# Roots of six norms on GpSimd with one power each, RMS norms tile by tile, in a macaron block on eight cores

## The chip, the cores and the metric

One Trainium2 chip, all eight cores. Each core runs the same program on its own share of the tokens; nothing is sent between cores. The metric is the time of the slowest core in microseconds (us). Before the change three runs took 264.14, 263.9 and 264.12 us, median 264.12.

## The reference

The input `x` holds 4 sequences of 256 tokens with 256 features, float32. Three blocks follow one another, each on a layer norm of `x` (epsilon 1e-5):

```
x = x + 0.5 * ffn(layernorm(x))    # attention layer with 16 heads of 128, then a mixture of experts
x = x + gla(layernorm(x))          # causal linear attention, 16 heads of 16
x = x + 0.5 * ffn(layernorm(x))    # the same ffn with the same weights
```

`ffn` is: an RMS norm, `q, k, v`, causal softmax, a product with `wo`, residual; then a second RMS norm, a softmax over 16 experts of which the 6 likeliest are kept, gated experts of 176 hidden columns each, one shared expert of 352, residual. `gla` is `q*cumsum(k*v) / (q*cumsum(k) + 1e-9)` with `elu(.)+1` on `q` and `k`, and a product with `W_out`. Each norm needs one reciprocal square root for each token.

## The kernel before

A core takes one tile of 128 tokens as its own (`OWN`, tile 1) and also computes the tile before it (tile 0, the past), whose keys and values the own tile needs in the second attention. The program runs through five parts: the first norm; attention layer 0 for both tiles (16 heads); the experts of layer 0 as 18 units (weight group, tile), ordered so that tile 0 ends first and its linear attention runs among the last units; then tile 1's linear attention and the third norm; attention layer 1 and the experts for the own tile alone.

Each engine has its instructions written out in program order, and semaphores alone join the engines. Products of float32 are made of a high and a low part: ScalarE rounds the high part of each weight piece (L526), GpSimd subtracts to get the low part (L457), and rounds some pieces itself (L452); PSUM results are split in the same way by ScalarE and VectorE (L515 and L744 for the transposed activations `hT`, L543 and L763 for `QK`, L535 and L752 for `V`). TensorE waits for a weight piece by `weight_ready`, which GpSimd raises piece by piece in one fixed order. Weight pieces come in through SP's queue, which waits for `weight_ready` before it reuses a place.

While TensorE has nothing to do it multiplies zeros (`keep_warm`, L1143, 512 columns each), a fixed number at each place in its program, so that such a filler also delays what stands behind it.

The reciprocal square roots before the change are made in two ways. VectorE's `rsqrt` makes them with seven instructions on one column, each of which waits for the one before (L394 variance scaled and shifted, L397 first guess, L400 square, L403, L406, L400 again, L409 result); two columns are interleaved. It is used for the first norms (`scales`, both tiles), the two RMS norms (`half_rstd`, L856), and both tiles of the linear attention (`g_rstd`). GpSimd's `root` does it with two instructions, a shift (L469) and a power of -0.5 (L472), for the third norm.

Four places matter for the change:

- The start. VectorE takes the statistics (L1012, L1015), makes both roots, then `shift` (L1018), from which ScalarE makes the own tile's `Z` (L642), and the past tile's `Z` (L730). TensorE transposes both (L1159), ScalarE and VectorE split them into `hT`, and `project_v`, `project_qk(0)`, `project_qk(1)` follow, which need weight pieces 0, 1 and 2. GpSimd works on the pieces 0 to 3 meanwhile.
- The end of attention, `rms_norm`. ScalarE makes `hT`, then the sums of squares of both tiles (L598), rounds two weight pieces (L526) and then waits for `rms_scaled` before `tanh` (L607). VectorE makes `half_rstd` for all tiles, then `rstd` and `up_scale` (L858, L859) and then `hidden` (L874, L881), whose result TensorE transposes (L1313).
- Tile 1's linear attention. VectorE centres `Z` (L936), does five steps of `rsqrt`, adds tile 0's output (L1005), makes `hT`, finishes the root; ScalarE's exponentials (L624) need it. Later two reciprocals (L989) stand ahead of two products (L995), which TensorE transposes (L1378) after eight fillers.
- The third norm, `past_norm` and `own_norm` on GpSimd.

## Time and profile before

| what | us |
|---|---|
| median of three runs | 264.12 |
| the profiled execution | 264.34 |
| its span on the slowest core (core 1) | 262.5 |
| spans of the other cores | 260.7 to 262.5 |
| TensorE busy | 252.4 (96% of the span) |
| VectorE busy | 197.8 (75%) |
| ScalarE busy | 157.5 (60%) |
| GpSimd busy | 170.2 (65%) |
| mean granted clock of the cores | 0.998 to 1.0 |

The span goes from the first to the last instruction of the core; the execution's own time has 1.8 us more around it. Busy time counts instructions on the engine, fillers included. A wait in a list of waits is idle time of an engine just before an instruction, put down to what released it. In a timeline a row gives the start, the duration, the engine and line, and in brackets the idle time before it with its releaser; rows marked x4 are four instructions merged, and overlapping ends are modelled.

### The profile page before, as it was taken

To read this page: it belongs to the slowest core of one execution; us is meant where nothing else is said; L and a number is where in the kernel's file an instruction comes from. 1 tells how busy PE (TensorE), PEld (TensorE's weight loads), DVE (VectorE), ACT (ScalarE), POOL (GpSimd) and SP (SyncE) were. 2 spreads that over 40 slices of the span, in tenths; PEclk is the share of its full clock that TensorE was granted. 3 is DMA by queue.
4 is the path that set the end of the run, shared out by engine and by line. 5 is a ranking of instruction groups with operands and counts; after the bars stand their busy time and mean duration, and the time that the engine had idled before them with its cause. 6 is when DMAs were issued, how large, how long until landed. Compare 5 with 4: busy or idle time off the path is not lost.

```text
span 262.5 us, 5571 instructions; the slowest of 8 cores (260.7 to 262.5 us)
## 1 busy us (share of the span) xinstructions
PE 252.4 (96%) x1852; PEld 231.0 (88%) x1852; DVE 197.8 (75%) x697; ACT 157.5 (60%) x404; POOL 170.2 (65%) x140
## 2 busy tenths in 40 slices
PE   8899999999998989999999999999999999999995
PEld 3589999999997779999999985588999999599994
DVE  3878888787877699455588988678988888488553
ACT  2479686878764566765447624246677776364551
POOL 2829899999955179999415823122999995066550
PEclk9999999999999999999999999999999999999999
DMA  5956658767354046787523450001646354223000
GB/s 153 289 174 136 168 157 237 170 197 166 104 157 150 31 120 164 189 213 202 157 84 80 122 123 0 2 0 40 145 151 160 110 133 150 84 85 95 2 0 20
DMA packets 15723, 32.29 MB, mean 123 GB/s; under 512 B 1744, under 2 KB 2384, under 8 KB 15696
## 3 DMA queue, kind: packets, MB, share of 16 engines
q1 hardware_dynamic: 15552, 31.74, 44.4%
q8 instruction: 15, 0.25, 0.4%
q10 hardware_dynamic: 144, 0.20, 0.2%
q14 instruction: 12, 0.10, 0.1%
HBM read 31.80 MB, written 0.13 MB: 122 GB/s over the span
## 4 chain that ended last, share of the span: by engine, by line
PE 62%; DVE 25%; ACT 8%; issue 2%; DMA 2%; POOL 1%; DVEq 0%; ACTq 0%
PE bank L1103 41%; PE bank L1250 5%; ACT bank L552 4%; PE bank L1206 4%; PE bank L1313 3%; DVE QK L763 3%; DVE work L798 3%; PE bank L1143 3%; DVE bank L781 2%; PE bank L1217 2%; DVE Vl L752 2%; DVE Cl L816 2%; PE bank L1120 2%; DVE work L881 2%; DMA front<-x_dram 2%
## 5 line engine op out<-in xcount | busy, mean ns | idle before, releaser
L457 POOL TENSOR_TENSOR ring_l<-raw,ring_h 128x512 fp32r<-128x512 f32 (+1 forms) x82 | 115.1, 1417 | 52.8 <-ACT ring_h L526 51.1
L526 ACT ACTIVATE ring_h<-raw 128x512 fp32r<-128x512 f32 (+1 forms) x67 | 45.3, 693 | 4.5 <-DMA raw<-att_dram 4.5
L1103 PE MATMUL bank<-ring_h,hT 128*128 128x256 f32 (+1 forms) x200 | 36.1, 301 | 0.0
L552 ACT ACTIVATE bank<-bank,nmax 128x256 f32<-128x256 f32 (+1 forms) x48 | 19.7, 410 | 25.8 <-DVE nmax L781 25.8
L874 DVE SCALAR_TENSOR_TENSOR work<-work,bank 128x192 f32<-128x192 f32 (+2 forms) x54 | 15.7, 332 | 20.3 <-ACT work L607 20.2
L1103 PEld LDWEIGHTS bank<-ring_h,hT 128*128 128x128 f32 x200 | 30.2, 189 | 0.2 <-DVE hT L744 0.2
L457 POOL TENSOR_TENSOR kept_l<-raw,kept_h 128x768 fp32r<-128x768 f32 (+3 forms) x18 | 29.7, 1660 | 0.8
L1103 PE MATMUL bank<-kept_h,hT 128*128 128x384 f32 (+3 forms) x144 | 28.2, 317 | 0.0
L1103 PE MATMUL bank<-hT,ring_h 128*128 128x256 f32 x192 | 28.1, 282 | 0.0
L1143 PE MATMUL bank<-zeros 128*128 128x512 bf16 x90 | 25.0, 410 | 1.2 <-DVE zeros L1008 1.2
L1206 PE MATMUL bank<-QK 128*128 128x128 f32 (+1 forms) x144 | 25.0, 298 | 0.2 <-DVE QK L771 0.2
L1103 PEld LDWEIGHTS bank<-hT,ring_h 128*128 128x128 f32 x192 | 25.1, 189 | 0.0
L1103 PEld LDWEIGHTS bank<-kept_h,hT 128*128 128x128 f32 x144 | 23.5, 188 | 0.0
L1103 PE MATMUL bank<-ring_l,hT 128*128 128x256 f32 (+1 forms) x100 | 22.3, 304 | 0.5 <-DVE Vl L752 0.4
L614 ACT ACTIVATE PT<-bank 128x384 fp32r<-128x384 f32 (+1 forms) x27 | 12.6, 466 | 16.9 <-PE bank L1313 16.7
L607 ACT ACTIVATE work<-bank,half_rstd 128x384 f32<-128x384 f32 (+2 forms) x27 | 14.8, 554 | 12.5 <-PE bank L1103 11.4
L763 DVE TENSOR_TENSOR QK<-bank,QK 128x512 fp32r<-128x512 f32 (+2 forms) x48 | 20.8, 460 | 2.1 <-ACT QK L543 2.1
L798 DVE TENSOR_SCALAR work<-bank,rinv 128x256 f32<-128x256 f32 (+1 forms) x48 | 19.6, 437 | 1.1
L781 DVE CUSTOM_DVE_ANT_0 bank<-bank,mask 128x256 f32<-128x256 f32 (+1 forms) x48 | 17.7, 396 | 2.7 <-PE bank L1206 2.5
L1206 PEld LDWEIGHTS bank<-QK 128*128 128x128 f32 x144 | 19.1, 190 | 0.6 <-DVE QK L771 0.4
L543 ACT ACTIVATE QK<-bank 128x512 fp32r<-128x512 f32 (+1 forms) x32 | 17.4, 544 | 3.7 <-PE bank L1103 3.6
L881 DVE SCALAR_TENSOR_TENSOR work<-bank,cw,work 128x176 f32<-128x176 f32 (+6 forms) x66 | 19.2, 343 | 0.3
(158 smaller groups left out, 603.4 us busy)
## 6 DMA issues: line engine op xcount, KB each, us to landing
raw<-att_dram SPq DMA_DIRECT2D x68, 256.0 KB, 3.4
raw<-gu_dram SPq DMA_DIRECT2D x18, 384.0 KB, 3.5
raw<-dn_dram SPq DMA_DIRECT2D x10, 384.0 KB, 3.2
raw<-gu_dram SPq DMA_DIRECT2D x4, 256.0 KB, 2.9
raw<-dn_dram SPq DMA_DIRECT2D x2, 256.0 KB, 4.2
raw<-gu_dram SPq DMA_DIRECT2D x1, 368.0 KB, 4.4
raw<-gu_dram SPq DMA_DIRECT2D x1, 352.0 KB, 6.5
front<-front_dram ACTq DMA_DIRECT2D x1, 194.0 KB, 4.1
```

Source lines behind the costliest of these rows:

```text
L457: nc.gpsimd.tensor_tensor(lo, raw_place(n), hi.bitcast(F32), ALU.subtract)\
L526: nc.scalar.activation(place(piece)[0], raw_place(n), ACT.Copy).then_inc(act_rounded, 1)
L543: nc.scalar.activation(QKh[:, 512 * (g % 2):512 * (g % 2) + qkn], qk_bank(g)[:, 0:qkn], ACT.Copy).then_inc(qk_hi, 1)
L552: last = nc.scalar.activation(score_bank(g)[:, a:b], score_bank(g)[:, a:b], ACT.Exp, bias=nmax[:, q:q + 1], scale=-1.0, accum_out=rsum[:, ...
L763: return v.tensor_tensor(QKl[:, a + o:a + o + n], qk_bank(g)[:, o:o + n], QKh[:, a + o:a + o + n].bitcast(F32), ALU.subtract)
L781: return v.tensor_tensor_reduce(out=score_bank(g)[:, a:b], in0=score_bank(g)[:, a:b], in1=added[:, a:b], scale=-SCALE, scalar=3.0e38, op0= ...
L798: last = v.tensor_scalar(probs[g % 2][:, a:b], score_bank(g)[:, a:b], rinv[:, q:q + 1], None, ALU.mult)
L874: made = [wrote(v.scalar_tensor_tensor(tanh_t[u % 2][:, o], tanh_t[u % 2][:, o], 1.0, gate_bank(u)[:, o], ALU.add, ALU.mult)) for o in halves]
L881: last = v.scalar_tensor_tensor(hid_t[u % 2][:, o], up_bank(u)[:, o], scale, tanh_t[u % 2][:, o], ALU.mult, ALU.mult)
L1103: last = nc.tensor.matmul(o, a, b, start=start and n == 0, stop=stop and n == len(hi + lo) - 1, skip_group_check=not (start and stop))
L1143: nc.tensor.matmul(idle[:, :], zeros[:, 0:P], zeros[:, :], start=True, stop=True)
L1206: last = nc.tensor.matmul(score_bank(g)[:, a:a + keys], part(qk, P * m, P)[q], part(qk, qn, keys)[k], start=n == 0, stop=q == 1, skip_grou ...
```

## The change

Four things are done at once.

1. The roots of the first norms (both tiles in one instruction of two columns), of both layers' RMS norms and of tile 1's linear attention are made by GpSimd with `root`: a shift and a power. VectorE hands over by a semaphore and waits for the result. Each root gets its own column of a new tile `shifted`, and GpSimd waits for its own shift. At the start GpSimd does the first roots ahead of weight piece 0. Tile 0's linear attention keeps its seven steps on VectorE.
2. The RMS norms go one tile at a time: ScalarE makes `hT` and squares of tile 0, then of tile 1; `tanh` of each tile waits for its own root and stands ahead of the weight roundings; VectorE makes `rstd` and `up_scale` for each tile in front of its use.
3. In tile 1's linear attention `hT_low` stands ahead of the addition of tile 0's output, and each half's reciprocal is followed at once by its product.
4. Fillers: 20 where 23 stood at the start, 3 where 5 stood and 4 where 8 stood in tile 1's linear attention.

VectorE at the start, before: behind the statistics (`mv`) stand fourteen steps of the roots.

```order
L1012 BN_STATS stats<-front 128x6 x2
L1015 BN_AGGR mv<-stats 128x2 x2
L394 TENSOR_SCALAR rv<-mv 128x1 x2
L397 TENSOR_SCALAR ry<-rv 128x1 x2
L400 TENSOR_SCALAR rt<-rv,ry 128x1 x2
L403 TENSOR_SCALAR rt<-rt 128x1 x2
L406 TENSOR_SCALAR ry<-rt,ry 128x1 x2
L400 TENSOR_SCALAR rt<-rv,ry 128x1 x2
L409 TENSOR_SCALAR scales<-rt,ry 128x1 x2
L1018 TENSOR_SCALAR shift<-mv,scales 128x1
L730 TENSOR_SCALAR Z<-front,mv,scales 128x256
```

The same place after; what follows `Z` is the root of the residual's norm, which both kernels make there.

```order
L1041 BN_STATS stats<-front 128x6 x2
L1044 BN_AGGR mv<-stats 128x2 x2
L1048 TENSOR_SCALAR shift<-mv,scales 128x1
L760 TENSOR_SCALAR Z<-front,mv,scales 128x256
L395 TENSOR_SCALAR rv<-mv 128x1 x2
```

Fourteen instructions are gone from the path between `mv` and `shift`. GpSimd at the start, after (`ring_h` and `ring_l` are the two parts of a weight piece in the ring of places):

```order
L512 MEMSET minus_half 128x2
L480 ISA
L480 TENSOR_SCALAR shifted<-mv 128x2
L481 TENSOR_TENSOR scales<-shifted,minus_half 128x2
L453 TENSOR_SCALAR ring_h<-raw 128x512
L458 TENSOR_TENSOR ring_l<-raw,ring_h 128x512 x2
L453 TENSOR_SCALAR ring_h<-raw 128x512
L458 TENSOR_TENSOR ring_l<-raw,ring_h 128x512 x7
```

Before, the row `L452 TENSOR_SCALAR ring_h` stood right behind the memset; now the two instructions of the roots stand ahead of it, and all weight pieces behind them.

ScalarE behind attention layer 0, before (`hT` four halves, `Z,ss` the squares, `work<-bank,half_rstd` the `tanh`):

```order
L515 ACTIVATE hT<-bank,front 128x128 x4
L598 ACTIVATE Z,ss<-Y 128x256 x2
L526 ACTIVATE ring_h<-raw 128x768 x2
L607 ACTIVATE work<-bank,half_rstd 128x352 x2
L659 ACTIVATE prob<-prob,rstd 128x16 x2
```

And after:

```order
L546 ACTIVATE hT<-bank,front 128x128 x2
L628 ACTIVATE Z,ss<-Y 128x256
L546 ACTIVATE hT<-bank,front 128x128 x2
L628 ACTIVATE Z,ss<-Y 128x256
L637 ACTIVATE work<-bank,half_rstd 128x352
L557 ACTIVATE ring_h<-raw 128x768
L637 ACTIVATE work<-bank,half_rstd 128x352
L557 ACTIVATE ring_h<-raw 128x768
```

Each tile's squares follow its `hT`, and the two weight pieces are rounded behind the `tanh` of each tile instead of ahead of both.

The diff, with context left out:

```diff
@@ -227,7 +227,7 @@
         rv, ry, rt = (sb(n, 2 * TILES) for n in ("rv", "ry", "rt"))
-        minus_half = sb("minus_half", TILES)
+        minus_half, shifted = sb("minus_half", TILES), sb("shifted", 8)
         zeros = sb("zeros", 512, BF16)
@@ -309,6 +309,7 @@
         own_stats, own_scale = sem("own_stats"), sem("own_scale")
+        first_stats, first_scales = sem("first_stats"), sem("first_scales")
         z_ready, zT_done, hT_hi, hT_ready = sem("z_ready"), sem("zT_done"), sem("hT_hi"), sem("hT_ready")
@@ -463,33 +464,60 @@
-            def root(t, variance):
-
-                dst, var, scale, eps = variance
-                nc.gpsimd.tensor_scalar(rv[:, TILES + t:TILES + t + 1], var, scale, eps, ALU.mult, ALU.add)\
-                    .then_inc(pool_step, 1)
-                pool.wait_ge(pool_step, 2 * t + 2)
-                return nc.gpsimd.tensor_tensor(dst, rv[:, TILES + t:TILES + t + 1], minus_half[:, t:t + 1], ALU.pow)
+            steps, roots = [0], [0]
+
+            def stepped(instruction):
+
+                steps[0] += 1
+                instruction.then_inc(pool_step, 1)
+                pool.wait_ge(pool_step, steps[0])
+
+            def root(dst, variance, scale, eps):
+
+                n = dst.shape[1]
+                own = shifted[:, roots[0]:roots[0] + n]
+                roots[0] += n
+                stepped(nc.gpsimd.tensor_scalar(own, variance, scale, eps, ALU.mult, ALU.add))
+                return nc.gpsimd.tensor_tensor(dst, own, minus_half[:, 0:n], ALU.pow)
+
+            def first_roots():
+
+                pool.wait_ge(first_stats, 1)
+                root(scales[:, 0:TILES], mv3[:, :, 1], 1.0 + RMS_EPS, LN_EPS * RMS_EPS).then_inc(first_scales, 1)
+
+            def rms_roots(L):
+
+                for n, t in enumerate(QUERY_TILES[L]):
+                    pool.wait_ge(ss_ready, TILES * L + n + 1)
+                    root(half_rstd[:, t:t + 1], ss[:, t:t + 1], 4.0 / D, 4.0 * RMS_EPS).then_inc(rms_scaled, 1)
+
+            def gla_root(t):
+
+                pool.wait_ge(z_ready, Z_AT[2, t] + 1)
+                root(g_rstd[:, t:t + 1], mv3[:, t, 1:2], 1.0, LN_EPS).then_inc(g_scaled, 1)
...
                 pool.wait_ge(own_stats, 1)
-                root(OWN, both_norms(OWN)).then_inc(own_scale, 1)
+                root(scales[:, OWN:OWN + 1], *both_norms(OWN)[1:]).then_inc(own_scale, 1)
...
                 pool.wait_ge(past_stats, 1)
-                root(0, both_norms(0)).then_inc(pool_step, 1)
-                pool.wait_ge(pool_step, 3)
+                stepped(root(scales[:, 0:1], *both_norms(0)[1:]))
                 p.tensor_scalar(cols(Z, 0), cols(X, 0), mv3[:, 0, 0:1], scales[:, 0:1], ALU.subtract, ALU.mult)\
...
-            nc.gpsimd.memset(minus_half[:, :], -0.5).then_inc(pool_step, 1)
+            stepped(nc.gpsimd.memset(minus_half[:, :], -0.5))
+            first_roots()
             for n in range(START):
                 split(n)
+            rms_at = [POSITION[SCHEDULE["moe", L, -1][0]] for L in range(2)]
             past_at = POSITION[SCHEDULE["moe", 0, PAST_ENDS + 4][0]]
             for n in range(START, past_at):
+                if n == rms_at[0]:
+                    rms_roots(0)
                 if n == SUMS_ROUNDED_AT:
@@ -498,9 +526,12 @@
                 split(n)
+            gla_root(1)
             past_norm()
...
             for n in range(next_at, len(ORDER)):
+                if n == rms_at[1]:
+                    rms_roots(1)
                 split(n)
@@ -591,12 +622,11 @@
-            def squares(L):
-
-                for n, t in enumerate(QUERY_TILES[L]):
-                    act.wait_ge(y_ready, TILES * L + n + 1)
-                    nc.scalar.activation(cols(Z, t), cols(Y, t), ACT.Square, accum_out=ss[:, t:t + 1])\
-                        .then_inc(ss_ready, 1)
+            def squares(L, n, t):
+
+                act.wait_ge(y_ready, TILES * L + n + 1)
+                nc.scalar.activation(cols(Z, t), cols(Y, t), ACT.Square, accum_out=ss[:, t:t + 1])\
+                    .then_inc(ss_ready, 1)
@@ -646,14 +676,14 @@
                 attention(L)
-                for t in QUERY_TILES[L]:
+                for n, t in enumerate(QUERY_TILES[L]):
                     hT_high(FFN_NORMS[L], t)
-                squares(L)
-                round_weights("moe", L, -1)
-                act.wait_ge(rms_scaled, L + 1)
+                    squares(L, n, t)
                 first = len(QUERY_TILES[L])
                 for i in range(first):
+                    act.wait_ge(rms_scaled, TILES * L + i + 1)
                     tanh(L, i)
+                    round_weights("moe", L, -1, slice(i, i + 1) if i + 1 < first else slice(i, None))
                 act.wait_ge(lshift, L + 1)
@@ -851,10 +881,11 @@
                     hT_low(FFN_NORMS[L], t)
-                dve.wait_ge(ss_ready, TILES * L + len(tiles))
-                rsqrt(*((half_rstd[:, t:t + 1], ss[:, t:t + 1], 4.0 / D, 4.0 * RMS_EPS) for t in tiles))
-                dve.sem_inc(rms_scaled, 1)
-                w = slice(tiles[0], tiles[-1] + 1)
+
+            def rms_scales(L, n):
+
+                w = slice(QUERY_TILES[L][n], QUERY_TILES[L][n] + 1)
+                dve.wait_ge(rms_scaled, TILES * L + n + 1)
                 v.tensor_scalar(rstd[:, w], half_rstd[:, w], 2.0, None, ALU.mult)
@@ -934,12 +965,10 @@
                 v.tensor_scalar(cols(Z, t), cols(X, t), mv3[:, t, 0:1], None, ALU.subtract).then_inc(z_ready, 1)
-                gla_scale(t, range(5))
-
-            def gla_scale(t, steps):
-                rsqrt((g_rstd[:, t:t + 1], mv3[:, t, 1:2], 1.0, LN_EPS), steps=steps)
-                if 6 in steps:
-                    dve.sem_inc(g_scaled, 1)
+
+            def gla_scale(t):
+                rsqrt((g_rstd[:, t:t + 1], mv3[:, t, 1:2], 1.0, LN_EPS))
+                dve.sem_inc(g_scaled, 1)
@@ -988,9 +1017,9 @@
-            def gla_quotient(t, last):
+            def gla_quotient(t, last, chunks=range(DC)):
                 dve.wait_ge(dve_step, last)
-                for c in range(DC):
+                for c in chunks:
                     o = slice(P * c, P * c + P)
@@ -1014,7 +1043,8 @@
             link(last)
-            rsqrt(*(both_norms(t) for t in range(TILES)))
+            dve.sem_inc(first_stats, 1)
+            dve.wait_ge(first_scales, 1)
             v.tensor_scalar(shift[:, OWN:OWN + 1], mv3[:, OWN, 0:1], scales[:, OWN:OWN + 1], -1.0, ALU.mult, ALU.mult)\
@@ -1026,7 +1056,10 @@
                 first = len(QUERY_TILES[L])
+                rms_scales(L, 0)
                 hidden(L, 0)
+                if first > 1:
+                    rms_scales(L, 1)
                 gating(L, 0)
@@ -1055,7 +1088,7 @@
                         gla_norm(0)
-                        gla_scale(0, range(5, 7))
+                        gla_scale(0)
                     if past == 5:
@@ -1065,17 +1098,16 @@
                     gla_norm(1)
+                    hT_low(2, 1)
                     gla_added(0)
-                    hT_low(2, 1)
-                    gla_scale(1, range(5, 7))
                     dve.wait_ge(x_gla, 1)
...
                     gla_fraction(1)
-                    gla_reciprocal(1, 0)
-                    gla_quotient(1, gla_reciprocal(1, 1))
+                    for c in range(DC):
+                        gla_quotient(1, gla_reciprocal(1, c), (c,))
                     hT_low(3, 0)
@@ -1386,7 +1418,7 @@
             pe.wait_ge(zeroed, 1)
-            keep_warm(23, bank[0])
+            keep_warm(20, bank[0])
             pe.wait_ge(ld_front, 16)
@@ -1431,9 +1463,9 @@
                     gla_sums(1)
-                    keep_warm(5, bank[4])
+                    keep_warm(3, bank[4])
                     transpose_z(3, 0)
-                    keep_warm(8, bank[4])
+                    keep_warm(4, bank[4])
                     gla_turn(1)
```

## Rows read from the trace of the kernel before

**Rows 1.** The page, section 4: shares of the chain that ended last, by engine.
```profile
PE 62%; DVE 25%; ACT 8%; issue 2%; DMA 2%; POOL 1%; DVEq 0%; ACTq 0%
```

**Rows 2.** Waits of PE, whole span: total us, times, longest us; one row of thirteen.
```profile
PE bank L1313 <- DVE PT L889: 0.8, 3, 0.3
```

**Rows 3.** Timeline of DVE, 5 to 10 us: start, duration, engine, line, tiles.
```profile
5.48 0.25 DVE L1015 BATCH_NORM_AGGREGATE mv<-stats 128x2 f32<-128x6 f32 x2
...
7.74 0.21 DVE L1018 TENSOR_SCALAR shift<-mv,scales 128x1 f32<-128x1 f32 x1
...
7.87 1.37 DVE L730 TENSOR_SCALAR Z<-front,mv,scales 128x256 f32<-128x256 f32 x1
```

**Rows 4.** Timeline of POOL, 5 to 12 us.
```profile
5.45 0.62 POOL L452 TENSOR_SCALAR ring_h<-raw 128x512 fp32r<-128x512 f32 x1 [4.63 <-DMA raw<-att_dram]
...
7.83 1.26 POOL L457 TENSOR_TENSOR ring_l<-raw,ring_h 128x512 fp32r<-128x512 f32 x1 [0.41 <-ACT ring_h L526]
...
9.80 1.28 POOL L457 TENSOR_TENSOR ring_l<-raw,ring_h 128x512 fp32r<-128x512 f32 x1
```

**Rows 5.** Timeline of PE, 0 to 14 us.
```profile
1.18 7.35 PE L1143 MATMUL bank<-zeros 128*128 128x512 bf16 x23 [1.18 <-DVE zeros L1008]
9.39 0.63 PE L1159 MATMUL bank<-front,Z 128*128 128x128 f32 x4 [0.86 <-DVE Z L730]
...
12.78 0.64 PE L1103 MATMUL bank<-hT,ring_l 128*128 128x256 f32 x4
```

**Rows 6.** Timeline of POOL and DVE, 167 to 169 us, the third norm.
```profile
167.30 0.19 POOL L469 TENSOR_SCALAR rv<-mv 128x1 f32<-128x1 f32 x1 [6.45 <-DVEq L946]
167.57 0.57 POOL L472 TENSOR_TENSOR scales<-rv,minus_half 128x1 f32<-128x1 f32 x1
...
168.17 0.41 DVE L730 TENSOR_SCALAR Z<-front,mv,scales 128x256 f32<-128x256 f32 x1 [1.02 <-POOL scales L472]
```

**Rows 7.** Timeline by engine, 91 to 98 us, behind attention layer 0.
```profile
91.20 3.63 POOL L457 TENSOR_TENSOR ring_l<-raw,ring_h 128x768 fp32r<-128x768 f32 x2 [8.00 <-ACT ring_h L526]
...
92.46 1.00 ACT L607 ACTIVATE work<-bank,half_rstd 128x352 f32<-128x352 f32 x2 [0.60 <-DVEq L856]
...
92.51 0.56 DVE L858 TENSOR_SCALAR rstd<-half_rstd 128x2 f32<-128x2 f32 x1
...
94.17 0.24 DVE L902 TENSOR_REDUCE mx<-bank 128x1 f32<-128x16 f32 x2
...
94.31 0.55 PE L1313 MATMUL bank<-front,work 128*128 128x128 f32 x3 [0.54 <-DVE work L881]
...
96.55 0.56 DVE L889 TENSOR_TENSOR PT<-bank,PT 128x384 fp32r<-128x384 f32 x1
```

**Rows 8.** Timeline by engine, linear attention of tile 0 (first row) and of tile 1.
```profile
139.45 1.58 PE L1336 MATMUL bank<-QK,hT 128*128 128x256 f32 x12
...
155.99 1.70 PE L1336 MATMUL bank<-QK,hT 128*128 128x256 f32 x12
...
158.51 0.77 POOL L472 TENSOR_TENSOR scales<-rv,minus_half 128x1 f32<-128x1 f32 x1
...
161.93 1.76 DVE L989 RECIPROCAL work<-work 128x128 f32<-128x128 f32 x2
163.73 0.49 DVE L995 TENSOR_TENSOR work<-work 128x128 f32<-128x128 f32 x2
...
162.38 1.89 PE L1143 MATMUL bank<-zeros 128*128 128x512 bf16 x8
164.11 0.50 PE L1378 MATMUL bank<-front,work 128*128 128x128 f32 x2
```

**Rows 9.** Timeline of PE, 228 to 235 us, behind attention layer 1.
```profile
233.98 0.49 PE L1313 MATMUL bank<-front,work 128*128 128x128 f32 x3
```

**Rows 10.** Stretches: length, then busy us and count of PE, PEld, DVE, ACT, POOL; PEclk, DMA share, GB/s.
```profile
2.00:4.00 2.00, 2.00 (x6) 0.76 (x5) 0.00 (x0) 0.65 (x2) 0.00 (x0) 1.00 0.87 224
...
6.00:8.00 2.00, 2.00 (x11) 0.94 (x10) 1.96 (x14) 0.64 (x2) 1.51 (x3) 1.00 1.02 318
```

## The prediction

> **What bounds the kernel now.** I read four views in this order. First the page's chain that ended last: TensorE has 62% of it and VectorE 25% [rows 1]; the reader sees that TensorE's own work is most of the time, so an edit counts only where TensorE stands idle, or runs fillers because something else is late. Second, the list of TensorE's waits. It is short, thirteen rows of which none is over 1.2 us or names a weight piece; the ones that matter here are 0.86 us for the first `Z` [rows 5], 0.54 us for the first hidden tile behind attention 0 [rows 7], and 0.8 us in three waits for `hidden_low` [rows 2]. What the fillers cover isn't in this list, so third I read the timelines at the four places where a root stands. Fourth, one stretch at each end of TensorE's start, for its clock.
>
> At the start the statistics end at 5.48 + 0.25 = 5.73, `shift` begins at 7.74 and `Z` of the past tile runs from 7.87 to 9.24 [rows 3]. TensorE's 23 fillers end at 8.53, it idles 0.86 us and transposes at 9.39 [rows 5]. The root is 2.0 us of a path that TensorE waits for.
>
> **The first norms.** Removed from the path: fourteen instructions, 7.74 - 5.73 = 2.01 us. Added: a hand-over to GpSimd, a shift, a power, and the hand-over back. The third norm does just this for one column, and VectorE sat idle 1.02 us for it [rows 6], 0.19 of it the shift and 0.57 the power. Two columns in one instruction have no row. Lower bound: two columns cost what one does, 1.02 us. Upper bound: twice the slower power, 2 x 0.77 [rows 8] instead of 0.57, so 1.02 + 0.97 = 1.99 us, which gives everything back. I take 1.07, near the one-column row, since the number of columns weighs little in such small instructions: on VectorE one with 256 columns takes 0.41 us and one with a single column 0.21 [rows 3, 6]. So `shift` begins at 5.73 + 1.07 = 6.80 instead of 7.74.
>
> That isn't yet TensorE's gain, because GpSimd's weight pieces now stand behind the roots. Before, GpSimd went from 5.45 to 9.80 + 1.28 = 11.08 for the pieces 0 to 2, with 0.41 us idle [rows 4], thus 5.22 us of work. Now it starts at about 6.80. `project_qk(1)` needs piece 2. Before, its first matmuls are the second pair of the four at 12.78 [rows 5], about 13.02, and the piece had been ready for 1.9 us. Now the piece is ready at 6.80 + 5.22 = 12.02.
>
> `Z` meets GpSimd as well. Before, `Z` took 1.37 us, where the same form took 0.41 in the third norm [rows 3, 6]: GpSimd's subtraction ran from 7.83 to 9.09 [rows 4], and `Z` ended 0.15 us later. So `Z` waited for the end of GpSimd's instruction. Now GpSimd goes straight from the power into the 0.62 us rounding of piece 0, while `Z` comes 0.13 us behind `shift`, so `Z` waits until 7.42 and ends about 7.6; the subtraction behind it is held up by some 0.15 us. The fillers, three fewer at the late rate of about 0.21 us (2 us hold 10 loads late and 5 early [rows 10]), end 0.64 us earlier, at 7.9. The transposes of tile 0 go at 7.9, `hT` of tile 0 is there at about 9.0 and of the own tile at 9.6; piece 0 is ready at 9.0 and piece 1 at 10.3. All of that is ahead of need for `project_qk(1)`, whose bound is then piece 2, at 12.02 + 0.15 and 0.1 for the semaphore: 12.27 instead of 13.02. **Gain 0.75 us.** Bounds: 0.85 with a one-column power and no hold-up; with the power at its upper bound piece 2 comes at 13.2 and the place is 0.2 us slower.
>
> The Trainium skill, page "SBUF — State Buffer", section "Who interferes with whom", puts the wait of `Z` down to an exclusive lock on a port pair that VectorE and GpSimd share: whoever starts first keeps it for the whole instruction. The trace agrees, 1.37 against 0.41 us. It speaks against this change, since it puts GpSimd's work in front of VectorE's `Z`; it adds no term beside the one above.
>
> What this gains goes through attention 0, where TensorE waits for no weight piece, and through attention 1 as a mere shift of the whole chain.
>
> **RMS norm of layer 0.** Before: TensorE ends the gates and ups of both tiles at 94.31 - 0.54 = 93.77 and waits 0.54 us for the hidden tile; then comes a second wait, at most 0.3 us [rows 2], for `hidden_low`, VectorE's L889 at 96.55 [rows 7]. Before, both `tanh` ran from 92.46, held by the roots of both tiles [rows 7]. Now the root of tile 0 starts behind its own squares and takes 1 us, so by estimate it is there at 90.5, about as early as the gate product; `tanh` runs some 1.7 us earlier, hidden 0 is ready by 92.7 and the 0.54 us are gone. What is late next is VectorE's gating, which needs `up` of tile 1. It began at 94.17 [rows 7] and `up` is done at about 93.77, so at most 0.4 us can be had. But ahead of it `up_scale` of tile 1 is now made, from two SBUF tiles. ScalarE rounds the first weight piece behind a `tanh` of 0.5 us and the wait for the gate, so GpSimd's subtraction comes 1 us later than at 91.20 [rows 7]: 3.63 / 2 = 1.82 us each, from about 92.2 to 94.0, and `up_scale` comes in the middle. Before, `rstd` took 0.56 us in just that position, ending with GpSimd's first subtraction at 93.02 [rows 7]. So the gating starts at about 94.07: **gain 0.1 us.** Bounds: 0.4 where the two don't meet; 0.25 us slower where GpSimd's piece slips on to 94.4. The two weight pieces come about 1 us later than before, the second at 96 instead of 94.83; TensorE's work on the first three units, which need neither, covers that, as the transpose at 94.31 is that of the first. If that cover went, each us late would cost a us.
>
> **RMS norm of layer 1.** Seven steps go, 1.8 us by the same reckoning for one column, and about 0.9 come. But TensorE goes into the transpose at 233.98 with no wait before it [rows 9]; gate, up and the next gate and up hide the norm. **Gain 0**; the two weight pieces whose rounding moves behind `tanh` come under 2 us later and are needed only three units on. The bound for a loss is 0.2 us, the largest I give to GpSimd's own lateness.
>
> **Tile 1's linear attention.** The root on GpSimd starts as soon as `Z` is there and ends 1 us later, ahead of the projections' end; VectorE's `hT_low` loses five steps and the addition ahead of it. The twelve products that wait for it took 1.70 us, those of tile 0, with nothing to wait for, 1.58 [rows 8]: 0.1 us gained. Then the reciprocals: before, both (161.93 to 163.69) and then both products, to 164.22 [rows 8]. The last product now stands behind the same work plus one more dependence, so it ends no earlier by itself: +0.05. The first ends 0.8 us earlier, which only makes TensorE's first transpose early. Eight fillers had ended at about 164.1, just as the products did [rows 8], so without cutting them nothing would show; six fewer take 1.3 us off TensorE and leave VectorE as the bound. VectorE is earlier by 0.1 (projection) and, by estimate, 0.1 (GpSimd's `Z` of the past moves off its work, having followed the power of 158.51 before). **Gain 0.15 us**, bounds 0.4 gained and 0.15 lost.
>
> **Sum.** 0.75 + 0.1 + 0 + 0.15 = 1.0 us. Against the profiled execution 264.34 - 1.0 = 263.34; that execution is 0.22 above the median of the runs, so the median should be 263.1.
>
> **Rivals.**
>
> *The roots give back at the start what they save.* If the two-column power costs 1.2 to 1.5 us, or `Z` loses to GpSimd's subtraction as well (to about 8.9), the start is worth 0 to 0.25 us: 264.12 - 0.4 = 263.7, in a range of 263.6 to 264.3. For it: no row of a two-column power, and `Z` did wait once. Against it: the blocked instructions end right behind the instruction they meet, never two.
>
> *The meetings with GpSimd don't come.* Then layer 0 gives 0.4 and the linear attention 0.3: 264.12 - 0.8 - 0.4 - 0.3 = 262.6. For it: only some of VectorE's instructions are slowed. Against it: the moved pieces fall right on `up_scale`.
>
> *TensorE's clock falls in the linear attention.* This is the slower side. The place: between the two transposes of L1378, now 0.7 to 1.2 us apart with no filler between them, behind only seven fillers. It decides once TensorE's idle time there makes the chip take the clock down. The price: early in the run TensorE does half as many fillers in 2 us as later (5 loads against 10 [rows 10]), the levels of 1.2 and 2.4 GHz; the granted clock of the rows is 1.00 in both. The output product, `project_v`, twelve fillers and the transposes behind them are about 4 us of work and would take 8: 264.12 - 0.85 + 3.7 = 267.0. Against it: an idle 0.86 us at the start [rows 5] was followed by no halved rate. The Trainium skill, page "TensorE: Matmul & The Clock Gate", section "HAM oscillation — how this bites in real kernels", says that idle gaps can bring the low clock back; by it the fillers taken out are what to fear. The trace of before has no such gap at full clock that ends in a fall.
>
> *Nothing reaches the end.* Some stage takes up the shift, a weight transfer for instance: 264.1. Against it, the waits for transfers stand at the start alone [rows 4].
>
> **Chances.** Forecast 0.52 (its own range 262.8 to 263.55), start gives back 0.2, no meetings 0.12, clock 0.07, nothing 0.09. A difference under 0.2% (0.53 us) can't be told from none: faster than 263.59 is 0.52 + 0.12 and none of the others, 0.64; same is most of the second and fourth, 0.26; slower is the clock and the upper edge of the others, 0.10. Range 262.2 to 264.6: it leaves out the clock and little else.
>
> **What would show it.** Right at the start: VectorE's `shift` at 6.8, `Z` ending with GpSimd's rounding at 7.6, TensorE in `project_qk(1)` at 12.3 with a wait on GpSimd. Behind attention 0: no wait for L881, gating about 0.4 us behind the end of `up`, a wait at the second transpose that has grown by 0.4 us. In the linear attention: the two transposes over 0.7 us apart, the second 0.15 us earlier relative to the start of the part. Wrong: `shift` at 7.3 or later; `Z` ending at 8.9; a filler of 0.43 us after the first 6 us; a TensorE wait on GpSimd in the experts.

## The result, and the profile after

The changed kernel takes 263.31 us, the median of 20 runs; the kernel before took 264.01 in 20 runs on the same chip. The ratio is 0.9974, with a 95% interval of 0.9964 to 0.9984: faster by 0.42 to 0.95 us. The forecast was 263.1, a gain of 1.0. A few runs in which one die's clock was held low are in none of the ratios, and where four experiments were measured together further down (17 fillers, `hidden_low` with both edits, no fillers at the quotients, all gains) many more runs, of before too, had a die at a clock of 0.98 and took about 2 us longer, which widens those intervals. The profiled execution took 262.99 us.

| | before | after |
|---|---|---|
| profiled execution, us | 264.34 | 262.99 |
| spans of the eight cores | 260.7 to 262.5 | 260.6 to 261.2 |
| slowest core | core 1 | core 3 |
| VectorE busy (share of the span) | 197.8 (75%) | 191.8 (73%) |
| GpSimd busy | 170.2 (65%) | 173.9 (67%) |

The page of after, its chain of the work that ended last:

```profile
PE 61%; DVE 23%; ACT 7%; POOL 3%; issue 2%; DMA 1%; DVEq 0%; ACTq 0%; POOLq 0%
```

VectorE's share of the chain fell from 25% [rows 1] to 23%. TensorE's waits on core 3 of after (total, times, longest) say where:

```profile
PE bank L1345 <- DVE PT L920: 1.4, 3, 0.9
...
PE bank L1410 <- DVE work L1024: 1.1, 2, 0.9
...
PE bank L1135 <- POOL ring_l L458: 0.2, 1, 0.2
```

Against [rows 2, 5, 7]: the waits for the first `Z` (0.86) and the first hidden tile (0.54) are gone. The waits for `hidden_low` (VectorE's low part of the hidden tile, L920, once L889) have grown from 0.8 to 1.4. Two are new, one for the quotients of the linear attention and one for a weight piece.

What follows rests on one table. The last instruction of a core depends on when its input arrived, and that differs by 1 us from core to core in each of these two profiles. So I took the length of each stretch on each of the eight cores from TensorE's timeline, and the median of eight; the start is counted from the end of `mv`, the statistics that come straight from the input.

| stretch, us, median of 8 cores | before | after |
|---|---|---|
| `mv` to the first scores | 8.50 | 7.96 |
| attention 0, to the first gate | 75.02 | 75.00 |
| first gate to the second transposes of hidden tiles (L1345) | 7.78 | 7.64 |
| to the transposes of tile 1's `Z` | 57.76 | 57.75 |
| projections of tile 1 to its output product | 9.07 | 9.02 |
| output product to the transposes of the third norm | 4.10 | 4.10 |
| attention 1, to the first gate of layer 1 | 60.51 | 60.50 |
| first to second transposes of hidden tiles, layer 1 | 3.66 | 3.50 |
| from there to the last matmul | 22.22 | 22.16 |

The two pieces that stand between the rows, 0.97 and 4.28 us, are the same in both. The differences are 0.54, 0.02, 0.14, 0.01, 0.05, 0, 0.01, 0.16 and 0.06: 0.99 us on a middle core. That is the medians' own distance: the eight spans less the end of `mv` (medians) are 261.55 - 4.97 = 256.58 before and 260.80 - 5.21 = 255.59 after. The interval of the runs, 0.42 to 0.95, lies a little lower. A run counts its slowest core and not the middle one, and which of the two readings is the better price of the change isn't settled by these runs.

Timelines of core 3 of after at the start: VectorE, GpSimd, TensorE.

```profile
6.95 0.21 DVE L1048 TENSOR_SCALAR shift<-mv,scales 128x1 f32<-128x1 f32 x1 [1.25 <-POOL scales L481]
7.08 0.57 DVE L760 TENSOR_SCALAR Z<-front,mv,scales 128x256 f32<-128x256 f32 x1
...
5.93 0.19 POOL L480 TENSOR_SCALAR shifted<-mv 128x2 f32<-128x2 f32 x1 [5.11 <-DVEq L1046]
6.21 0.71 POOL L481 TENSOR_TENSOR scales<-shifted,minus_half 128x2 f32<-128x2 f32 x1
6.89 0.62 POOL L453 TENSOR_SCALAR ring_h<-raw 128x512 fp32r<-128x512 f32 x1
7.59 2.51 POOL L458 TENSOR_TENSOR ring_l<-raw,ring_h 128x512 fp32r<-128x512 f32 x2
10.07 0.62 POOL L453 TENSOR_SCALAR ring_h<-raw 128x512 fp32r<-128x512 f32 x1
10.77 2.54 POOL L458 TENSOR_TENSOR ring_l<-raw,ring_h 128x512 fp32r<-128x512 f32 x2
...
8.11 0.95 PE L1191 MATMUL bank<-front,Z 128*128 128x128 f32 x4
...
12.12 0.51 PE L1135 MATMUL bank<-hT,ring_l 128*128 128x256 f32 x2 [0.21 <-POOL ring_l L458]
```

`mv` ends at 5.45 + 0.25 = 5.70, 0.03 us from core 1 of before. `shift` comes 1.25 us later instead of 2.01. `Z` ends at 7.65, just behind GpSimd's rounding (6.89 + 0.62 = 7.51). `project_qk(1)` then waits for the first of the two subtractions from 10.77 on, which is piece 2: TensorE reads it at 12.12.

Behind attention 0, core 3 of after: GpSimd, VectorE, TensorE.

```profile
91.44 3.83 POOL L458 TENSOR_TENSOR ring_l<-raw,ring_h 128x768 fp32r<-128x768 f32 x2 [0.96 <-ACT ring_h L557]
...
89.79 0.15 DVE L890 SCALAR_TENSOR_TENSOR up_scale<-half_rstd 128x1 f32<-128x1 f32 x1
...
91.84 1.46 DVE L890 SCALAR_TENSOR_TENSOR up_scale<-half_rstd 128x1 f32<-128x1 f32 x1
93.22 0.24 DVE L933 TENSOR_REDUCE mx<-bank 128x1 f32<-128x16 f32 x2
...
95.60 0.56 DVE L920 TENSOR_TENSOR PT<-bank,PT 128x384 fp32r<-128x384 f32 x1
...
92.81 0.49 PE L1345 MATMUL bank<-front,work 128*128 128x128 f32 x3
...
96.30 0.52 PE L1345 MATMUL bank<-front,work 128*128 128x128 f32 x3 [0.90 <-DVE PT L920]
```

The first transposes have no wait. `up_scale` of tile 1, one column, takes 1.46 us beside GpSimd's subtraction, which runs from 91.44 to about 93.3; tile 0's took 0.15 (that the form of the instruction decides is tested below). The gating (`mx`) starts behind it, and at the second transposes TensorE waits 0.90 us for `hidden_low`, which stands behind the gating.

### The profile page after: what moved, and what is told of

Same layout as the page of the kernel before. It is cut to its first block, busy times and chain, and to the rows that moved or that the text cites. A ratio compares the mean times of both kernels' runs of the same rounds, so it can differ in the third digit from the quotient of the medians.

```text
span 261.2 us, 5522 instructions; the slowest of 8 cores (260.6 to 261.2 us)
## 1 busy us (share of the span) xinstructions
PE 250.6 (96%) x1843; PEld 230.4 (88%) x1843; DVE 191.8 (73%) x657; ACT 157.7 (60%) x404; POOL 173.9 (67%) x150
## 4 chain that ended last, share of the span: by engine, by line
PE 61%; DVE 23%; ACT 7%; POOL 3%; issue 2%; DMA 1%; DVEq 0%; ACTq 0%; POOLq 0%
PE bank L1135 40%; PE bank L1282 5%; ACT bank L583 4%; PE bank L1238 4%; DVE QK L793 3%; DVE work L828 3%; PE bank L1345 3%; DVE bank L811 2%; PE bank L1249 2%; PE bank L1175 2%; DVE Vl L782 2%; DVE Cl L846 2%; PE bank L1152 2%; DVE work L912 2%; DMA front<-x_dram 1%
## 5 line engine op out<-in xcount | busy, mean ns | idle before, releaser
L1175 PE MATMUL bank<-zeros 128*128 128x512 bf16 x81 | 23.5, 420 | 1.2 <-DVE zeros L1037 1.2
```

The costliest lines, as they stand in the source:

```text
L1175: nc.tensor.matmul(idle[:, :], zeros[:, 0:P], zeros[:, :], start=True, stop=True)
```

## The experiments

All kernels compute the full result. "Before" in a set is the kernel before on the same chip in that set.

### The start: fillers and roots apart

Three kernels made from the kernel before, with one or both edits of the start:

```
-            keep_warm(23, bank[0])
+            keep_warm(20, bank[0])          # fillers alone; fillers and roots

-            rsqrt(*(both_norms(t) for t in range(TILES)))
+            dve.sem_inc(first_stats, 1)
+            dve.wait_ge(first_scales, 1)    # roots alone (23 fillers); fillers and roots
```

Fillers alone:

> The kernel before with 20 fillers at the start instead of 23, nothing else. Theory 1 (the root is what TensorE waits for at the start, and the fillers cost nothing): no change, 0 us, and the first products of scores(0) stand at the same time on the median of the cores (13.5 us). Theory 2 (in the trace of before, cores 0 and 5 have Z ready at 7.5 but transpose only when the fillers end at 8.5, so on such cores the fillers are the bound, while on cores 1 to 4 Z meets GpSimd): such cores gain about 0.5 us, the ones whose Z meets GpSimd gain nothing; since the time is that of the slowest core, 0 to -0.2 us, and the median core's scores(0) about 0.2 us earlier.

Roots alone, with 23 fillers:

> The kernel before with the roots of the first norms on GpSimd and the 23 fillers kept. Theory 1: scores(0) 0.3 us or more earlier on the median core, as in the changed kernel, and -0.3 to -0.75 us of time. Theory 2: Z comes at 7.6 on every core and no longer as late as 9.3, but cores with late fillers transpose at 8.5 as before; median core 0 to 0.15 us earlier, the slowest core 0.5 us earlier or more, time -0.2 to -0.5 us, since the slowest core sets it.

Both:

> The kernel before with the whole start of the change: roots on GpSimd and 20 fillers. Theory 1: the same as with 23 fillers. Theory 2: the median core's scores(0) 0.3 us earlier, as in the changed kernel (13.2), more than either edit alone; spread of the cores' spans about 0.6 us instead of 1.8. Time -0.35 to -0.6 us, more than half of the change's 0.7.

Measured against before: fillers alone 0.9987 (0.9954 to 1.0021), roots alone 0.9986 (0.9961 to 1.0011), both 0.9971 (0.9955 to 0.9988). From `mv` to the first scores, medians: 8.25, 8.32 and 8.14 against 8.50 before and 7.96 after. Each edit alone gives about 0.2 and both 0.36 (0.54 in the changed kernel, whose start is the same). These medians are rough: three profiles with the old start (before, and the RMS norms and the linear attention alone, below) read 8.50, 8.58 and 8.56, and seven with the start of the change read 7.95 to 8.14. The distance between the two starts is clear of that scatter, the shares of the two edits hardly are. The reading is this: with 23 fillers an early `Z` waits for the fillers, and with the old root a late `Z` is waited for. The medians hide what decides. The cores of one kernel stand apart by how `Z` meets GpSimd, as here in before on core 7, VectorE and GpSimd:

```profile
7.93 0.41 DVE L730 TENSOR_SCALAR Z<-front,mv,scales 128x256 f32<-128x256 f32 x1
...
8.60 1.26 POOL L457 TENSOR_TENSOR ring_l<-raw,ring_h 128x512 fp32r<-128x512 f32 x1 [0.74 <-ACT ring_h L526]
```

There the weight piece came later than on core 1, GpSimd subtracted only from 8.60 on, `Z` took 0.41 and the first scores stood 7.77 us behind `mv`. On cores 1 and 2, where `Z` took 1.37 and 1.40, it was 8.73 and 8.76. In the four kernels with the old root (before, fillers alone, and the two below with the RMS roots alone and the linear attention alone), `Z` took 0.7 us or more on 13 of 32 cores. In the ten with the new root it took 0.57 to 0.76 on all 80: GpSimd is always at a rounding when `Z` comes, since both wait for the same root. In the changed kernel the time from `mv` to the scores is 7.95 to 7.97 on the six cores whose `mv` ends after 5.0 us. So the change takes away the cases in which `Z` met a subtraction (8.8) and moves the good ones (7.76) to 7.96. Where `mv` ends before 5.0 us, other things are late (8.35 and 8.38 on cores 0 and 2 of after: the last filler, a weight transfer); in the profiles of before and after no such core is the slowest, and how many of them a profile happens to have moves these medians.

Late cases don't all go. In the seven profiles with the start of the change, `mv` ends after 5.0 us on 40 cores; 34 take 7.94 to 7.98, and six take 8.25 to 8.69. On five of the six, GpSimd stands idle ahead of its second subtraction for ScalarE's rounding of a weight piece that landed late, here on core 2 of the kernel with another form of `up_scale` (below), which took 8.50 and was the slowest of its profile:

```profile
7.27 1.27 POOL L458 TENSOR_TENSOR ring_l<-raw,ring_h 128x512 fp32r<-128x512 f32 x1
8.95 1.27 POOL L458 TENSOR_TENSOR ring_l<-raw,ring_h 128x512 fp32r<-128x512 f32 x1 [0.41 <-ACT ring_h L557]
```

### What bounds the start now

The changed kernel with ScalarE's half of `Z` ahead of its rounding and three fillers fewer:

```
+            act.wait_ge(shift_ready, 1)
+            nc.scalar.activation(cols(Z, OWN), cols(X, OWN), ...)
             round_weights("start", 0, 1)
...
-            keep_warm(20, bank[0])
+            keep_warm(17, bank[0])
```

> The changed kernel, with two edits at the start: ScalarE makes its own half of Z before it rounds piece 1 of the start weights instead of behind it, and TensorE gets 17 fillers ahead of the transposes of Z instead of 20 (both halves of the norm are still computed). In the changed kernel the first transposes of Z stand at 8.09 to 8.12 us on cores 0, 3 and 5, right behind the last filler, while VectorE's half of Z ends at 6.7, 7.6 and 7.3 and ScalarE's half at 7.8 on core 0. Theory A (after the change the start is bound by the fillers and by ScalarE's order of work, so the earlier root is partly idle): the transposes come at 7.4 to 7.7, project_qk(1) starts up to 0.4 earlier, the first scores at 12.9 instead of 13.20 (median of the cores), and the kernel takes 0.3 us less than the changed one, about 262.9. Theory B (GpSimd's roundings and subtractions bound the start: on cores 1, 3, 4 and 7 TensorE waits 0.21 us for L458 at 11.5 to 12.1): the transposes come earlier, the wait for L458 grows by as much, first scores at 13.1 to 13.2, no gain (263.2).

Measured: 0.9988 (0.9956 to 1.0021), too wide to decide. The trace decides. TensorE on core 0 of this kernel:

```profile
7.42 0.60 PE L1191 MATMUL bank<-front,Z 128*128 128x128 f32 x4
...
11.40 0.50 PE L1135 MATMUL bank<-hT,ring_l 128*128 128x256 f32 x2 [0.20 <-POOL ring_l L458]
```

The transposes come at 7.42 instead of 8.09 on that core, yet the first scores stand 7.96 to 7.99 behind `mv` on all eight cores. TensorE reaches piece 2 early and waits for it. The second theory holds for the cores whose `mv` ends after 5.0 us: from `mv` on, the hand-over, the two instructions of the root, and GpSimd's roundings and subtractions of pieces 0 to 2 make 7.95 us, which neither fewer fillers nor ScalarE's new order shortens, and a late weight piece lengthens. Cores with an early `mv` may gain by the cut: cores 0 and 2 (`mv` at 4.98 and 4.90) take 7.96 and 7.98 here, where two such cores of the changed kernel took 8.35 and 8.38.

### The RMS norms alone

The kernel before with the new RMS norms of both layers; first norms, linear attention and fillers as before.

> The kernel before with the RMS norms of the change alone (roots on GpSimd, tile by tile, roundings behind tanh). From the traces: between the first gate of layer 0 and the second transpose of the experts 7.65 us instead of 7.78, so -0.13 us there. In layer 1 the prediction said 0; the rival says -0.2 us, because the second transpose of layer 1's experts waited 0.2 us for VectorE, too short for the list of waits, and VectorE is now 1 us ahead there: from the first transpose to the end of the span 28.3 us instead of 28.5. Time -0.1 by the prediction, -0.35 by the rival.

Measured: 0.9978 (0.9952 to 1.0004). Stretches: first gate to second transposes 7.65 (before 7.78), layer 1's transposes 3.50 (3.66), then 22.17 (22.22). What the table shows for both layers is there up to the rounding, 0.13 + 0.16 + 0.05 = 0.34 us, and belongs to this part.

### `up_scale` in another form

The changed kernel with one instruction rewritten, so that its second SBUF operand is a scalar for each partition:

```
-  v.scalar_tensor_tensor(up_scale[:, w], half_rstd[:, w], 2.0, half_rstd[:, w], ALU.mult, ALU.mult)
+  v.tensor_scalar(up_scale[:, w], half_rstd[:, w], half_rstd[:, w], 2.0, ALU.mult, ALU.mult)
```

> The changed kernel with up_scale made by a tensor_scalar with half_rstd as input and as pointer scalar instead of a scalar_tensor_tensor with two tiles from SBUF; the product is the same. Theory (two inputs from SBUF meet GpSimd's instruction and wait for its end): tile 1's up_scale in layer 0 takes 0.15 us instead of 1.46, the gating then starts when up of tile 1 is done, 0.2 us earlier, and the stretch from the first gate to the second transpose goes from 7.64 to about 7.45 us; time -0.2 us. Rival (any instruction of VectorE there would wait, since it is GpSimd being busy that slows it): up_scale stays at 1.4 us and the stretch at 7.64.

Measured: 0.9957 (0.9938 to 0.9976). VectorE and TensorE on core 2:

```profile
92.08 0.20 DVE L890 TENSOR_SCALAR up_scale<-half_rstd 128x1 f32<-128x1 f32 x1
93.24 0.26 DVE L933 TENSOR_REDUCE mx<-bank 128x1 f32<-128x16 f32 x2 [0.96 <-PE bank L1135]
...
96.34 0.52 PE L1345 MATMUL bank<-front,work 128*128 128x128 f32 x3 [0.71 <-DVE PT L920]
```

The same place beside the same subtraction, and 0.20 us instead of 1.46. But VectorE then stands idle 0.96 us until TensorE ends `up` of tile 1: the meeting had cost 0.19 us, by which the stretch falls (7.64 to 7.45) and TensorE's wait too (0.90 to 0.71). The sum had seen both ends of this: 0.1 gained with the meeting, 0.4 without; measured are 0.14 and 0.33.

The Trainium skill, page "SBUF — State Buffer", section "Who interferes with whom", says that a VectorE instruction with two SBUF inputs contends with GpSimd's reads, and that one with a single SBUF input, outside the modes that use both ports, doesn't. The pair 1.46 and 0.20 us agrees.

### `hidden_low` ahead of the gating

In the changed kernel, `hidden_low(L, 0)` moved from behind the gating to in front of `gating(L, 1)`:

```
                     hidden(L, 1)
+                    hidden_low(L, 0)
                 gating(L, 1)
```

> The changed kernel with hidden_low of the first unit of layer 0 ahead of the search for the greatest six (part 1 of the gating) instead of behind it. In the changed kernel TensorE waits 0.9 us there for it. Theory (the gating chain of VectorE is what took the place of the root): the wait falls to about 0.2 us, the stretch from the first gate to the second transpose from 7.64 to about 7.0 us, and the time falls by 0.5 us, as VectorE has about 1 us in hand at the third transpose. Rival (VectorE is behind there anyway): the wait moves to the third transpose, and the time stays.

Measured: 0.9961 (0.9938 to 0.9984). The stretch to the second transposes falls from 7.64 to 6.94, and the next grows from 57.75 to 58.48. Core 4: TensorE, VectorE, GpSimd.

```profile
95.90 0.52 PE L1346 MATMUL bank<-front,work 128*128 128x128 f32 x3 [0.20 <-DVE PT L920]
...
103.87 0.52 PE L1346 MATMUL bank<-front,work 128*128 128x128 f32 x3 [0.82 <-DVE PT L920]
...
98.97 2.86 DVE L895 SCALAR_TENSOR_TENSOR front<-Y,front 128x256 f32<-128x256 f32 x2
...
95.90 5.64 POOL L458 TENSOR_TENSOR ring_l<-raw,ring_h 128x768 fp32r<-128x768 f32 x3 [0.34 <-ACT ring_h L557]
```

The wait went from the second transposes to the fourth. VectorE's two half residuals (L895, both inputs in SBUF) end at 98.97 + 2.86 = 101.83, 0.29 us behind the last of GpSimd's three subtractions in a row (95.90 + 5.64 = 101.54), and `hidden_low` of the fourth transposes stands behind them. They end 12.85 us behind the first gate on core 3 of the changed kernel, and 12.88 here. TensorE can't get past that point earlier, whatever is won before it. So the 0.90 us wait at the second transposes is worth less than 0.1 us: taking it away only uncovers the one behind it.

With both edits:

> The changed kernel with the hidden layer's low part of pair 0 (PT) made on VectorE ahead of the gating, and up_scale as a tensor_scalar; the full result is computed. With the first edit alone, the stretch from first gate to second transposes fell from 7.64 to 6.94, and the next one, to the transposes of the output, grew from 57.75 to 58.48: 65.39 and 65.42 together. Theory A (VectorE's whole queue sets the pace of these experts, so an earlier PT only moves the wait to the third or fourth transposes): 65.2 together, as with the tensor_scalar alone (65.21), wherever the wait stands; about 263.2 us. Theory B (the wait came back only because up_scale stood 1.46 us beside GpSimd's subtraction): 64.5 to 64.7 together, about 262.6 us.

Measured: 0.9947 (0.9908 to 0.9986). The two stretches are 6.74 and 58.48, 65.22 together; with the new form alone 65.21, and 65.39 in the changed kernel. The first theory, that a fixed point further on sets the pace, gave 65.2; that only the meeting of `up_scale` had brought the wait back is refuted. Why does the form of `up_scale` still give its 0.19? Because VectorE makes GpSimd late ahead of those three subtractions. ScalarE and GpSimd on core 3 of the changed kernel:

```profile
93.91 0.51 ACT L689 ACTIVATE prob<-prob,rstd 128x16 f32<-128x16 f32 x2 [0.57 <-DVE prob L935]
94.69 1.57 ACT L557 ACTIVATE ring_h<-raw 128x768 fp32r<-128x768 f32 x2
...
95.60 1.83 POOL L458 TENSOR_TENSOR ring_l<-raw,ring_h 128x768 fp32r<-128x768 f32 x1 [0.33 <-ACT ring_h L557]
```

`up_scale` holds up the first step of the gating, this the exponential of ScalarE (0.57 us idle; 0.37 with the new form), this the rounding behind it, and this GpSimd, which idles 0.33 us before the first of the three and 0.14 with the new form. The half residuals end 12.68 us behind the first gate instead of 12.85.

### The linear attention alone, and with its fillers

The kernel before with only the new linear attention of tile 1 (root, order, fillers):

> The kernel before with tile 1's linear attention of the change alone: root on GpSimd, hT_low first, reciprocal and product in pairs, 3 and 4 fillers for 5 and 8. The prediction: 0.15 us less from the start of the projections to the output product. The traces of before and after say less: 6.17 + 2.90 = 9.07 us before, 5.52 + 3.50 = 9.02 after, so 0.05 us. Time 0 to -0.15 us, too small for the rounds; the stage decides, and it should read 9.02 if the stage doesn't depend on the other parts. If the clock fell behind the gap between the two transposes, the twelve fillers behind them would take 5 us instead of 2.8.

Measured: 0.9985 (0.9962 to 1.0008); projections to output 9.02 against 9.07. The changed kernel with the eight and five fillers of before:

```
-                    keep_warm(3, bank[4])
+                    keep_warm(5, bank[4])
...
-                    keep_warm(4, bank[4])
+                    keep_warm(8, bank[4])
```

> The changed kernel with the 5 and 8 fillers of before in tile 1's linear attention, nothing else. The prediction said that without cutting them nothing of this part would show: then the stretch from the projections to the output product is 9.07 us again. Rival: the second product of VectorE is the bound either way, since it ends at 8.2 us behind the start of the projections while thirteen fillers would end at about 8.1: then 9.02 to 9.05, and the cut fillers bought nothing.

Measured: 0.9974 (0.9953 to 0.9995); projections to output 9.02. The fillers cost nothing: VectorE's second quotient is what TensorE's second transpose waits for either way. What the root should have given isn't there either. TensorE's twelve products of tile 1 as in [rows 8], their weight loads, before and then after:

```profile
L1336 PEld LDWEIGHTS bank<-QK,hT x12: 186/192/193, 156.0 to 157.3; 128*128 128x128 f32 x12
its engine sat idle before it (us, times) until:
  ACT hT L515: 0.4, 1
```

```profile
L1368 PEld LDWEIGHTS bank<-QK,hT x12: 186/192/192, 155.0 to 156.3; 128*128 128x128 f32 x12
its engine sat idle before it (us, times) until:
  ACT hT L546: 0.4, 1
```

In both, what TensorE's loads wait 0.4 us for is ScalarE's high part, which the root has nothing to do with, and not VectorE's low part behind the root. That wait stands ahead of the first load; the first of the twelve products then takes 0.39 us and the others 0.28, which is the whole distance of 1.70 from 1.58, in both kernels.

### The fillers and the clock

The changed kernel without the fillers around the first transposes of the quotients:

```
-                    keep_warm(3, bank[4])
                     transpose_z(3, 0)
-                    keep_warm(4, bank[4])
                     gla_turn(1)
```

> The changed kernel without the 3 and 4 fillers around the two transposes of the own tile's linear attention (the full result is computed). They stand in the time in which TensorE waits for the quotients. Theory A (the clock held because these fillers kept TensorE at work; the changed kernel leaves longer gaps there): without them the granted clock falls behind these transposes, and the 12 fillers at 165.5, 2.76 us long, take up to twice that; the stretch after the output grows by 1 us or more, 264 to 267 us. Theory B (the gaps are too short to matter, as the fall forecast as a rival also assumed wrongly): the 12 fillers stay at 2.76, from the start of the projections to the output 9.02 or less, 263.2 us.

Measured: 1.0040 (0.9992 to 1.0087), spans of 261.4 to 263.3. Two stretches of core 6, the slowest, and TensorE's two transposes (stretch, length, busy time of TensorE, its loads, VectorE, ScalarE, GpSimd, granted clock, share of the DMA engines, GB/s):

```profile
160.00:164.00 4.00, 1.47 (x6) 0.67 (x6) 3.75 (x10) 1.03 (x4) 0.00 (x0) 0.72 0.00 2
164.00:170.00 6.00, 5.75 (x24) 3.92 (x24) 2.89 (x11) 0.54 (x2) 0.76 (x2) 0.62 0.00 0
...
162.17 0.48 PE L1410 MATMUL bank<-front,work 128*128 128x128 f32 x1 [1.81 <-DVE work L1024]
163.36 0.48 PE L1410 MATMUL bank<-front,work 128*128 128x128 f32 x1 [0.71 <-DVE work L1024]
```

The same on core 3 of after, with the four fillers between:

```profile
160.00:164.00 4.00, 2.85 (x14) 1.13 (x11) 3.82 (x10) 1.18 (x4) 0.00 (x0) 1.00 0.01 2
164.00:170.00 6.00, 5.52 (x35) 3.85 (x35) 3.40 (x12) 1.06 (x4) 0.76 (x2) 1.00 0.00 0
...
160.75 1.03 PE L1175 MATMUL bank<-zeros 128*128 128x512 bf16 x4
162.06 0.33 PE L1410 MATMUL bank<-front,work 128*128 128x128 f32 x1 [0.29 <-DVE work L1024]
163.25 0.33 PE L1410 MATMUL bank<-front,work 128*128 128x128 f32 x1 [0.86 <-DVE work L1024]
```

TensorE is idle for 1.81 us and, behind one transpose, for 0.71 us more. The granted clock has a mean of 0.72 in the first stretch and of 0.62 in the second, so it is at the lower level of 1.2 GHz for most of the second. It fell inside the first idle time: read in half microseconds, its mean is 1.00 up to 161.5, then 0.77, and 0.50 from 162. This is the worst core. All eight have the 1.81 us, but on the other seven the mean of the second stretch is 0.72 to 0.88, and on cores 1 to 3 the first stretch still has 1.00. The stretch behind the output product grew from 4.10 to 5.20 on the middle core and to 6.12 on core 6. With fillers and idle times of 0.29 and 0.86 us the clock stayed at 1.00. So the rival's mechanism is real: it appears when the seven fillers that the change keeps are taken out as well. Its price was forecast as 3.7 us and is 1.1 on the middle core and 2.0 on the slowest, since part of those stretches is waiting and not TensorE's work, and the clock comes back within them.

The Trainium skill, page "TensorE: Matmul & The Clock Gate", section "HAM oscillation — how this bites in real kernels", has idle gaps bring the low clock back; this pair of runs shows it.

### All gains together

The changed kernel with the new form of `up_scale` and the two edits at the start:

> The changed kernel with the two edits of the run before (own Z on ScalarE first, 17 fillers) and up_scale written as a tensor_scalar instead of a scalar_tensor_tensor; the full result is computed. The stretch from the first gate of layer 0 to the second transposes of the experts took 7.64 in the changed kernel and 7.45 with the tensor_scalar alone: that should show again, 7.45. Theory A: the two gains add, since they lie at different places of TensorE's chain: 0.19 and 0.3, 262.7 to 262.8, 1.3 us under the kernel before (ratio 0.995). Theory B (start bound by GpSimd): 263.0.

Measured: 0.9942 (0.9909 to 0.9976). First gate to second transposes 7.45, as expected; `mv` to scores 7.95 on the middle core, no gain at the start: the second theory again. (Two of its cores, with `mv` at 4.62 and 4.89, took 10.75 and 8.39, where GpSimd stood idle 1.66 and 0.28 us for ScalarE's rounding of a weight piece.) Among the versions, the new form of `up_scale` alone has the firmest gain over both kernels (0.9957, 0.9938 to 0.9976, against the changed kernel's 0.9974, 0.9964 to 0.9984). Its 0.2 us over the changed kernel is within these intervals; that it is there is shown by the stretch, not by the runs.

## Why the prediction came out as it did

**First norms, 0.75 forecast: right for the core that it was read on, too much for the rest.** Each piece came as worked out: GpSimd's rounding held `Z` until 7.65, `project_qk(1)` waited for GpSimd at 12.12 (12.27 forecast), and from `mv` to the scores core 1 of before took 8.73 and core 3 of after, with the same `mv`, 7.96: 0.77. Mis-sized was the root with its hand-overs, 1.25 instead of 1.07: two columns cost 0.71 for the power where one takes 0.55 to 0.57. It didn't show in the sum, because the hold-up of 0.15 us that was put on GpSimd's subtraction didn't come (6.89 + 0.62 = 7.51, and the subtraction starts at 7.59); two small misses cancel. The step that failed is that one core stood for all. Cores 1 and 2 were the two on which `Z` had met a subtraction for 1.4 us; core 7 of before hadn't met one, took 7.77, and would have lost 0.2. The prediction says nothing of a weight piece that lands late either. The middle core gains 0.54.

**RMS norm of layer 0, 0.1 forecast, 0.14 measured.** The 0.54 us wait went, `up_scale` of tile 1 met GpSimd's subtraction and ended with it at 93.3, and the wait at the second transposes grew by 0.6, where 0.4 was forecast. The new form of `up_scale` confirms the reading, with 0.19 as the price of the meeting. Counted from the first gate, the gating begins at 4.56 us (93.22 - 88.66) against 4.70 on core 1 of before (94.17 - 89.47), which is the whole gain, and GpSimd's subtraction at 2.78 against 1.73, 1.05 us later where 1 was forecast.

**RMS norm of layer 1, 0 forecast, 0.22 measured.** This step failed. I looked at the first transposes, at which TensorE didn't wait, and not at the second. Before, VectorE and TensorE on core 1:

```profile
236.72 0.86 DVE L881 SCALAR_TENSOR_TENSOR work<-bank,cw,work 128x176 f32<-128x176 f32 x3
...
236.76 0.87 PE L1103 MATMUL bank<-kept_h,PT 128*128 128x256 f32 x6
237.64 0.55 PE L1313 MATMUL bank<-front,work 128*128 128x128 f32 x3
```

L881 ends at 237.58 and TensorE goes on at 237.64, 0.88 us behind the start of its product at 236.76. After, on core 3, with VectorE 0.5 us ahead at 235.91, it is 0.72 us behind:

```profile
235.05 0.86 DVE L912 SCALAR_TENSOR_TENSOR work<-bank,cw,work 128x176 f32<-128x176 f32 x3
...
235.69 0.88 PE L1135 MATMUL bank<-kept_h,PT 128*128 128x256 f32 x6
236.41 0.49 PE L1345 MATMUL bank<-front,work 128*128 128x128 f32 x3
```

TensorE had waited 0.16 us. The timeline of its products gives no bracket for a wait that short, and merged rows cover it; the timeline of its weight loads on core 1 of before has it, and that of core 3 of after doesn't:

```profile
237.64 0.31 PEld L1313 LDWEIGHTS bank<-front,work 128*128 128x128 f32 x3 [0.21 <-DVE work L881]
```

That accounts for 0.16 of the 0.22. The other 0.06, behind these transposes, comes with the RMS norms too, but what makes it isn't shown.

**Tile 1's linear attention, 0.15 forecast, 0.05 measured.** Of the two tenths that were to come from an earlier VectorE neither came. The 1.70 against 1.58 us of the twelve products were put down to `hT_low` and thus to the root; they were ScalarE's. GpSimd's `Z` moved from 159.39 to 157.57 and VectorE's work between didn't get shorter. "Without cutting them nothing would show" was wrong as well: with all thirteen fillers the stretch is the same 9.02. The transposes were 1.19 us apart (over 0.7 forecast), and the second came 0.05 earlier, not 0.15.

**The sum.** 1.0 forecast; by stretches 0.99 on the middle core, with the start too high by 0.2, layer 1 too low by 0.22 and the linear attention too high by 0.1. That they cancel is luck. The runs give 0.70, from 0.42 to 0.95.

**The rivals.** The start did not give back what it saved on the middle core, though it runs on a new bound. The meetings with GpSimd came in both places. The clock didn't fall; without the seven fillers that were left it did. And the gains did reach the end: the stretches between the places changed by 0.02 us or less.

## What to carry to other kernels

Read a start on every core before pricing it: with input and weights arriving at different times, one core shows a collision and the next doesn't, and a change that fixes an order is worth the difference to the worst core and nothing, or less, to the best. When a wait is taken away, look for the next instruction that another engine's long operation pins in place; the 0.9 us wait at the second transposes could be moved but not removed, because two residual additions further on end just behind a GpSimd subtraction in any case. Where a small VectorE instruction stands beside GpSimd's long ones, try it with one tensor input from SBUF and a scalar operand; here that was worth 0.19 us. And look at the waits of the weight loads as well as at those of the products.

## What the runs showed of the hardware

A GpSimd power on two columns takes 0.71 us against 0.55 to 0.57 for one (0.77 for one of the two in the third norm, [rows 8]), and 1.25 us pass on VectorE between the end of the statistics and the next instruction, hand-overs included, on every core. The same product of a column takes VectorE 1.46 us beside a GpSimd subtraction as `scalar_tensor_tensor` and 0.20 as `tensor_scalar`, while a `tensor_scalar` of 256 columns does wait (`Z`, 0.57 to 1.40 us against 0.40). TensorE's clock fell on all eight cores where idle times of 1.81 and 0.71 to 0.86 us stood around one transpose, on one core inside the first of them, and stayed with 0.29 and 0.86.
